# Banded attention: turning the softmax reciprocals with TensorE from broadcast columns instead of from a widened copy

## The chip, the cores and the metric

One core of one Trainium2 chip runs the whole program. The metric is the device time of one execution in microseconds, as a median of several executions. The engines that matter here are TensorE (PE in the rows; its weight loads are PEld), VectorE (DVE), ScalarE (ACT) and GpSimd (POOL). Each works through its own list of instructions in order and waits on semaphores for the others.

## The reference, cut to what matters

The program computes two layers. Each layer normalises x, runs an attention and a mixture of experts on the result, and adds both to x. Only the first layer's attention is touched: 4 sequences of 1024 tokens, 16 heads of 64, in blocks of 128 queries that see their own and the previous block of keys under a band.

```python
scores = jnp.einsum('bhnqd,bhnkd->bhnqk', qb, kcat) * scale
scores = jnp.where(valid[None, None], scores, jnp.asarray(-1e+30, scores.dtype))
attn = jax.nn.softmax(scores, axis=-1)
ctx = jnp.einsum('bhnqk,bhnkd->bhnqd', attn, vcat)
...
return merged @ Wo.T + bo
```

The kernel doesn't divide the probabilities. It sums the exponentials of each row, and multiplies the finished context by the reciprocal of that sum.

## The kernel before, in words

`banded_attention` handles the heads in four groups of four. A block is 128 queries of one group in one sequence: 8 blocks to a group and sequence, 32 to a sequence, 128 in all. The work is a software pipeline in steps, written out by hand and the same on every engine: at step s, TensorE makes the scores of block s, turns the probabilities of block s-1, sums the context of block s-2 and projects the output of block s-4. The projections of queries, keys and values for the next group lie between, by `units_at`: query and key units at the steps with s mod 8 of 4, 5, 0 and 1, values at 7 and 2, and none at 3 and 6. The last six steps of the last sequence have none either. A hardware loop runs over the sequences, with a first and a last part outside of it.

The order on each engine within step s:
- TensorE (lines 427 to 436): `score(s)`, the first unit, `project_out(s-4)`, `turn(s-1)`, the second unit, `context(s-2)`.
- VectorE (lines 502 to 511): the low parts of keys, `normalise(s-3)`, `invert(s-2)`, `mask_scores(s)`, `add_out(s-4)`, `keep_turned(s-1)`, then the rotation of projected units.
- ScalarE (lines 555 to 569): `keep_scale(s-3)`, the exponentials of two heads of block s, `keep_turned(s-1)`, the high parts of queries and keys, the exponentials of the other two heads, `keep_values`.
- GpSimd adds the rotated halves, splits queries, copies the normalised input of each sequence (line 326), and scatters rows for the experts.

The context of a block comes out of TensorE transposed: 128 rows are two heads of 64, the columns are queries. The reciprocals lie the other way, one for each query (row) and head (column), so they have to be turned and repeated over the 64 rows of their head. Before, VectorE takes the reciprocals of the four sums (line 483), waits for that, and copies each of the four 64 times into `wide`, 128 x 256 (line 486). TensorE turns the two halves of `wide` into columns 256 to 511 of bank 6 (line 405), and then sums the context into columns 0 to 255 (line 410): for each pair of heads, each half of the keys and each head of the pair one f32 matmul on half of the array's columns; the first block of a sequence has only one half of the keys. When all of it is summed, ScalarE copies the turned reciprocals from bank 6 into `scale` (line 553), and VectorE multiplies the context by it into `ctxT` (line 492). TensorE may touch bank 6 again after that: `context` waits for `ctxT_ready` of the block before, for both copies of the turned probabilities (`probT_act`, `probT_dve`), and for `wide_ready`.

The two score banks and the projections share two pairs of banks in turn. `begin` (line 337) makes each use wait until the use two places back is read: for scores that is VectorE's masking, for queries and keys its rotation, for values ScalarE's copy in `keep_values` (line 527).

Of the kernel before, what the change touches and what calls it, by code (L numbers as in the profile page):

```python
# [11 lines left out]
P = 128  # L12
# [4 lines left out]
NH, HD, W = 16, 64, 128  # L17
G, GH = 4, 4
# [16 lines left out]
ONE = 1  # L35
# [16 lines left out]
def count_from_one(nc, sem):  # L52


    made = []

    def make(name):
        made.append(sem(name))
        return made[-1]

    def start():
        with nc.Block() as block:
            @block.sync
            def _(sp):
                for semaphore in made:
                    sp.sem_inc(semaphore, ONE)

    return make, start
# [143 lines left out]
def banded_attention(nc, x, xnT, qkv_dram, wo, biases, cos, sin, mask, ident, scatter, sb, ps, sem, alone):  # L212
# [6 lines left out]
    sem, start = count_from_one(nc, sem)  # L219
# [8 lines left out]
    k_hi, k_lo = sb("a0_k_hi", [P, 2, S], F32R), sb("a0_k_lo", [P, 2, S], F32R)  # L228
    v = sb("a0_v", [P, TB, GH * HD])
    masked = sb("a0_masked", [P, 2, GH, 2 * W])  # L230
    negmax, rowsum, rinv = sb("a0_negmax", [P, 2, GH]), sb("a0_rowsum", [P, 4, GH]), sb("a0_rinv", [P, GH])
    prob, probT = sb("a0_prob", [P, 2, GH, 2 * W]), sb("a0_probT", [P, 2, 2 * GH, W])
    wide, scale, ctxT = sb("a0_wide", [P, 2, GH * HD]), sb("a0_scale", [P, 2, 2, W]), sb("a0_ctxT", [P, 2, 2, W])

    qk_loaded, v_loaded, xnb_ready = sem("a0_qk_loaded"), sem("a0_v_loaded"), sem("a0_xnb_ready")
    projected, rotated, qk_ready = sem("a0_projected"), sem("a0_rotated"), sem("a0_qk_ready")
# [1 line left out]
    v_projected, v_ready = sem("a0_v_projected"), sem("a0_v_ready")  # L238
    scored, masked_ready, prob_ready = sem("a0_scored"), sem("a0_masked_ready"), sem("a0_prob_ready")
    prob_turned, probT_act, probT_dve = sem("a0_prob_turned"), sem("a0_probT_act"), sem("a0_probT_dve")  # L240
    wide_ready, ctx_summed, scale_ready, ctxT_ready = sem("a0_wide_ready"), sem("a0_ctx_summed"), sem("a0_scale_ready"), sem("a0_ctxT_ready")
    out_ready, out_added, recip_done = sem("a0_out_ready"), sem("a0_out_added"), sem("a0_recip_done")

    NB = G * TB
# [50 lines left out]
    with nc.Block() as block:  # L295
# [39 lines left out]
        def _(pe):  # L335
            def program(b, stages, last):
# [58 lines left out]
                def context(m):  # L395
                    g, n = m // TB, m % TB
                    if n in (0, TB // 2):
                        pe.wait_ge(v_ready, ONE + b * 2 * G + 2 * g + (1 if n == 0 else 2))
                    pe.wait_ge(probT_act, ONE + b * NB + m + 1)
                    pe.wait_ge(probT_dve, ONE + b * NB + m + 1)  # L400
                    pe.wait_ge(ctxT_ready, ONE + b * NB + m)
                    pe.wait_ge(wide_ready, ONE + b * NB + m + 1)

                    for pair in range(2):
                        nc.tensor.transpose(ps[:, 6, 256 + pair * W:256 + (pair + 1) * W], wide[:, m % 2, pair * P:(pair + 1) * P], ident[:])
                    for pair in range(2):
                        for half in range(0 if n else 1, 2):
                            for odd in range(2):
                                h = 2 * pair + odd
                                ins = nc.tensor.matmul(ps[odd * HD:(odd + 1) * HD, 6, pair * W:(pair + 1) * W],  # L410
                                                       v[:, n - 1 + half, h * HD:(h + 1) * HD], probT[:, m % 2, 2 * h + half, :],
                                                       start=half == 0 or n == 0, stop=half == 1)
                    ins.then_inc(ctx_summed, 1)
# [13 lines left out]
                for s in stages:  # L427
                    if is_block(s, last):
                        score(s)
                    make(units_at(s, last)[0:1])  # L430
                    for stage, m in ((project_out, s - 4), (turn, s - 1)):
                        if is_block(m, last):
                            stage(m)
                    make(units_at(s, last)[1:])
                    if is_block(s - 2, last):
                        context(s - 2)
# [4 lines left out]
        def _(dve):  # L441
            def program(b, stages, last):
# [37 lines left out]

                def invert(m):
                    dve.wait_ge(prob_ready, ONE + (b * NB + m + 1) * GH)
                    nc.vector.reciprocal(rinv[:], rowsum[:, m % 4, :]).then_inc(recip_done, 1)
                    dve.wait_ge(recip_done, ONE + b * NB + m + 1)
                    dve.wait_ge(ctx_summed, ONE + b * NB + max(m - 1, 0))
                    nc.vector.tensor_copy(wide[:, m % 2, :].rearrange("p (h d) -> p h d", d=HD),
                                          rinv[:, :, None].to_broadcast([P, GH, HD])).then_inc(wide_ready, 1)

                def normalise(m):
                    dve.wait_ge(scale_ready, ONE + b * NB + m + 1)  # L490
# [11 lines left out]
                for s in stages:  # L502
                    for what, u in units_at(s - 2, last):
                        if what == "qk" and unit(u)[2]:
                            split_keys(u)
                    for stage, m in ((normalise, s - 3), (invert, s - 2), (mask_scores, s), (add_out, s - 4), (keep_turned, s - 1)):
                        if is_block(m, last):
                            stage(m)
                    for what, u in units_at(s, last):
                        if what == "qk":  # L510
                            rotate(u)
# [876 lines left out]
def build(nc, src, out):  # L1388
# [8 lines left out]
    with ExitStack() as held:  # L1397
# [27 lines left out]
        def flat(rows):  # L1425
# [11 lines left out]
        held = ExitStack()  # L1437
        scatter = Scatter(nc, "s0_", xn_all, plans[0], flat(rows_in[0]), TILES0 * P - 1, NT // (B * G), sb, sem, alone)
        banded_attention(nc, x, xnT, src["qkv0"], t["wo0"], t["bias0"], t["cos0"], t["sin0"], t["mask"], t["ident"],
                         scatter, sb, ps, sem, alone)  # L1440
        held.close()
# [114 lines left out]
```

## Time and profile before

| What | Value |
|---|---|
| median of 3 runs | 2411.04 us (2407.93 to 2412.28) |
| the profiled execution's own time | 2413.67 us |
| its span | 2411.9 us |
| TensorE busy in the span | 2020.5 us (84%) |
| VectorE busy | 1528.1 us (63%) |
| ScalarE busy | 1323.5 us (55%) |
| GpSimd busy | 579.1 us (24%) |

The span is the time from the first to the last instruction of the profiled execution. Busy times count from the start of an instruction to its end. Matmuls overlap, so their durations in sum are more than the time that TensorE was busy, and the distance of two starts says what a matmul takes of the engine's time. In a row that merges several instructions the time is from the first one's start to the last one's end. In square brackets stands how long the engine was idle before, and which instruction it waited for.

### The profile page before, as it was taken

The page shows a single profiled execution, that of the slowest core. Times are in us where ns is not written, and L with a number is a line of the kernel's source. Part 1 is how long each engine was busy: PE and PEld are TensorE (multiplying, and loading weights), DVE is VectorE, ACT ScalarE, POOL GpSimd, SP SyncE. Part 2 cuts the span into 40 slices and gives each one's busy share as a digit, 9 for nine tenths or more (in the row PEclk, how much of TensorE's full clock was granted, in tenths as well). Part 3 has the DMA queues.
Part 4 walks back from the last instruction along what each step waited for, and adds up shares of the span by engine and source line. Part 5 has one row for each costly group of instructions (what it writes and reads, how often), then busy time and mean ns, then how long its engine had stood idle before and what let it go on. Part 6 is the DMA issues. An engine that isn't in the chain of part 4 may idle for free. (4 is left out here: it accounts for less than half of the span.)

```text
span 2411.9 us, 44702 instructions
## 1 busy us (share of the span) xinstructions
PE 2020.5 (84%) x12912; PEld 1194.9 (50%) x12913; DVE 1528.1 (63%) x3338; ACT 1323.5 (55%) x3127; POOL 579.1 (24%) x624
## 2 busy tenths in 40 slices
PE   4599989989999979999224899999999999995991
PEld 4367666666767656666122333343343334332770
DVE  5588777877778752222354977877777787860332
ACT  1256556555655545656101376777677677774440
POOL 0333343433434311111555003000300210000115
PEclk6799999999999999999656799999999999998995
DMA  8000000000100011111210000000000000001112
GB/s 269 26 18 17 17 26 23 17 18 17 30 19 17 17 45 39 39 38 39 74 36 9 1 1 9 1 2 1 10 1 2 1 10 1 1 1 74 44 44 75
DMA packets 53803, 67.99 MB, mean 28 GB/s; under 512 B 9313, under 2 KB 42977, under 8 KB 52962
## 3 DMA queue, kind: packets, MB, share of 16 engines
q1 hardware_dynamic: 43618, 45.03, 5.9%
q0 software_dynamic: 9984, 20.47, 2.9%
q8 instruction: 104, 1.70, 0.3%
q14 instruction: 97, 0.79, 0.1%
HBM read 41.35 MB, written 24.12 MB: 27 GB/s over the span
## 5 line engine op out<-in xcount | busy, mean ns | idle before, releaser
L1256 DVE TENSOR_REDUCE a_halfmax<-ps 128x2 f32<-128x1024 f32 x512 | 601.6, 1220 | 133.8 <-PE ps L1143 131.9
L1366 ACT ACTIVATE a_probT<-ps 128x512 f32<-128x512 f32 x1024 | 544.7, 601 | 248.1 <-PE ps L1196 247.1
L1196 PE MATMUL ps<-a_qm,a_padded 64*128 64x512 f32 x1024 | 362.5, 446 | 28.5 <-ACT a_padded L1319 17.9
L536 ACT ACTIVATE a_prob<-a_masked,a_negmax 128x256 f32<-128x256 f32 (+1 forms) x512 | 249.2, 488 | 209.0 <-DVE a_negmax L467 209.0
L1196 PEld LDWEIGHTS ps<-a_qm,a_padded 64*128 64x128 f32 x1024 | 160.0, 186 | 328.9 <-ACT a_probT L1366 275.7
L1143 PE MATMUL ps<-a_padded,a_qs 64*128 64x512 f32 x1024 | 284.1, 475 | 44.4 <-DVE a_halfmax L1256 24.5
L357 PE MATMUL ps<-a_xnb,a_w_qk 128*128 128x512 f32 x512 | 257.2, 628 | 36.8 <-DMA a_w_qk<-in_qkv 19.8
L1206 PE MATMUL ps<-a_probT,a_vaug 128*32 128x512 f32 x2048 | 275.0, 609 | 0.7 <-ACT a_probT L1366 0.7
L316 POOL TENSOR_TENSOR a_qk<-a_rope 128x512 f32<-128x512 f32 x128 | 163.3, 1288 | 339.5 <-DVE a_rope L450 338.5
L809 POOL DMA_DIRECT2D rows_out<-e_y x120 | 64.7, 539 | 653.9 <-DVE e_y L894 316.8
L467 DVE CUSTOM_DVE_ANT_0 a_masked<-ps,mask 128x256 f32<-128x256 f32 (+1 forms) x512 | 176.8, 399 | 9.2 <-PE ps L380 9.2
L1143 PEld LDWEIGHTS ps<-a_padded,a_qs 64*128 64x128 f32 x1024 | 117.2, 192 | 126.7 <-DVE a_halfmax L1256 47.6
L889 DVE TENSOR_TENSOR e_h<-e_act_out,ps 128x512 f32<-128x512 f32 x76 | 52.3, 688 | 191.0 <-ACT e_act_out L862 191.0
L357 PEld LDWEIGHTS ps<-a_xnb,a_w_qk 128*128 128x128 f32 x512 | 90.3, 196 | 114.4 <-issue 72.3
L410 PE MATMUL ps<-a_probT,a_v 128*64 128x128 f32 x1920 | 133.1, 279 | 0.0
L479 DVE COPY a_probT<-ps 128x512 f32<-128x512 f32 (+1 forms) x128 | 83.7, 654 | 73.9 <-PE ps L390 73.7
L390 PE MATMUL ps<-ident,a_prob 128*128 128x128 f32 x960 | 127.1, 274 | 1.2 <-ACT a_prob L536 1.2
L842 PE MATMUL ps<-down,e_hT 128*128 x960 | 126.8, 275 | 0.0
L842 PEld LDWEIGHTS ps<-down,e_hT 128*128 128x128 f32 x960 | 116.8, 192 | 0.0
L410 PEld LDWEIGHTS ps<-a_probT,a_v 128*64 128x64 f32 x1920 | 102.2, 136 | 21.5 <-issue 21.5
L390 PEld LDWEIGHTS ps<-ident,a_prob 128*128 128x128 f32 x960 | 108.6, 141 | 4.3 <-ACT a_prob L536 1.6
L727 POOL DMA_INDIRECT rows_in<-s_xn,s_index x96 | 97.6, 1017 | 41.0 <-issue 24.2
(186 smaller groups left out, 3229.3 us busy)
## 6 DMA issues: line engine op xcount, KB each, us to landing
a_w_qk<-in_qkv SPq DMA_DIRECT2D x16, 512.0 KB, 3.6
e_xt<-rows_in SPq DMA_DIRECT2D x120, 64.0 KB, 1.8
rows_out<-e_y POOLq DMA_DIRECT2D x120, 64.0 KB, 1.8
rows_in<-n_zeros SPq DMA_DIRECT2D x1, 4864.0 KB, 28.9
up<-in_up SPq DMA_DIRECT2D x2, 2048.0 KB, 14.4
down<-in_down SPq DMA_DIRECT2D x2, 2048.0 KB, 7.4
rows_in<-n_zeros SPq DMA_DIRECT2D x1, 2816.0 KB, 38.6
x<-in_x SPq DMA_DIRECT2D x8, 256.0 KB, 5.6
```

The costliest lines, as they stand in the source:

```text
L316: nc.gpsimd.tensor_tensor(qk[:, u % NQK, :], rope[:, u % 2, 0, :], rope[:, u % 2, 1, :], ALU.add).then_inc(qk_ready, 1)
L357: ins = nc.tensor.matmul(banks[:, half, :], w_qk[:, at:at + P], xnb[:, tokens(c)], start=True, stop=True)
L390: ins = nc.tensor.transpose(ps[:, 4 + h // 2, (h % 2) * 256 + half * W:(h % 2) * 256 + (half + 1) * W], prob[:, m % 2, h, half * W:(half + ...
L410: ins = nc.tensor.matmul(ps[odd * HD:(odd + 1) * HD, 6, pair * W:(pair + 1) * W], v[:, n - 1 + half, h * HD:(h + 1) * HD], probT[:, m % 2, ...
L467: nc.vector.tensor_tensor_reduce(masked[:, m % 2, h, keys(m)], score_view(m, last)[:, h % 2, h // 2, keys(m)], mask[:, keys(m)], -(HD ** - ...
L536: nc.scalar.activation(prob[:, m % 2, h, keys(m)], masked[:, m % 2, h, keys(m)], ACT.Exp, bias=negmax[:, m % 2, h:h + 1], scale=-1.0, accu ...
L842: ins = nc.tensor.matmul(ps[:, 6 + j, 0:D], hT[:, 1 - j, f * P:(f + 1) * P], row(w_down, down_of * FB + f), start=f == 0, stop=f == FB - 1 ...
L1143: ins = nc.tensor.matmul(banks[:, j, :], qs[rows, k % 2, t * P:(t + 1) * P], padded[rows, k % G, pair, c * CH:(c + 1) * CH], start=True, s ...
L1196: nc.tensor.matmul(line_bank(n), padded[rows, k % G, HEADS[i] % 2, kt * P:(kt + 1) * P], qm[rows, k % 2, qc * CH:(qc + 1) * CH], start=Tru ...
L1206: ins = nc.tensor.matmul(SUMS[head * SH:(head + 1) * SH, :], vaug[:, kt, (k % G) * GH + head, :], probT[:, (step * GH + i) % NPB, :], star ...
L1256: nc.vector.tensor_reduce(halfmax[:, k % 2, t, pair::2, c], banks, AX.X, ALU.max, negate=True).then_inc(dve_free, 1)
L1366: nc.scalar.activation(probT[:, u % NPB, :], line_bank(n), ACT.Exp, scale=HD1 ** -0.5).then_inc(line_free, 1)
```

## The change

`wide` and its semaphore are gone. The reciprocals get two buffers and are signalled by `recip_done` alone, after a wait for the context of two blocks back. TensorE takes each head's column of reciprocals, repeated 64 times by a stride of zero, as the stationary operand and the identity as the moving one: four f32 matmuls of 128 rows by 64 columns, each into the 64 rows of its head, in place of two transposes.

```diff
--- before.py
+++ after.py
@@ -228,9 +228,9 @@
     k_hi, k_lo = sb("a0_k_hi", [P, 2, S], F32R), sb("a0_k_lo", [P, 2, S], F32R)
     v = sb("a0_v", [P, TB, GH * HD])
     masked = sb("a0_masked", [P, 2, GH, 2 * W])
-    negmax, rowsum, rinv = sb("a0_negmax", [P, 2, GH]), sb("a0_rowsum", [P, 4, GH]), sb("a0_rinv", [P, GH])
+    negmax, rowsum, rinv = sb("a0_negmax", [P, 2, GH]), sb("a0_rowsum", [P, 4, GH]), sb("a0_rinv", [P, 2, GH])
     prob, probT = sb("a0_prob", [P, 2, GH, 2 * W]), sb("a0_probT", [P, 2, 2 * GH, W])
-    wide, scale, ctxT = sb("a0_wide", [P, 2, GH * HD]), sb("a0_scale", [P, 2, 2, W]), sb("a0_ctxT", [P, 2, 2, W])
+    scale, ctxT = sb("a0_scale", [P, 2, 2, W]), sb("a0_ctxT", [P, 2, 2, W])
 
     qk_loaded, v_loaded, xnb_ready = sem("a0_qk_loaded"), sem("a0_v_loaded"), sem("a0_xnb_ready")
     projected, rotated, qk_ready = sem("a0_projected"), sem("a0_rotated"), sem("a0_qk_ready")
@@ -238,7 +238,7 @@
     v_projected, v_ready = sem("a0_v_projected"), sem("a0_v_ready")
     scored, masked_ready, prob_ready = sem("a0_scored"), sem("a0_masked_ready"), sem("a0_prob_ready")
     prob_turned, probT_act, probT_dve = sem("a0_prob_turned"), sem("a0_probT_act"), sem("a0_probT_dve")
-    wide_ready, ctx_summed, scale_ready, ctxT_ready = sem("a0_wide_ready"), sem("a0_ctx_summed"), sem("a0_scale_ready"), sem("a0_ctxT_ready")
+    ctx_summed, scale_ready, ctxT_ready = sem("a0_ctx_summed"), sem("a0_scale_ready"), sem("a0_ctxT_ready")
     out_ready, out_added, recip_done = sem("a0_out_ready"), sem("a0_out_added"), sem("a0_recip_done")
 
     NB = G * TB
@@ -399,10 +399,12 @@
                     pe.wait_ge(probT_act, ONE + b * NB + m + 1)
                     pe.wait_ge(probT_dve, ONE + b * NB + m + 1)
                     pe.wait_ge(ctxT_ready, ONE + b * NB + m)
-                    pe.wait_ge(wide_ready, ONE + b * NB + m + 1)
-
+                    pe.wait_ge(recip_done, ONE + b * NB + m + 1)
                     for pair in range(2):
-                        nc.tensor.transpose(ps[:, 6, 256 + pair * W:256 + (pair + 1) * W], wide[:, m % 2, pair * P:(pair + 1) * P], ident[:])
+                        for odd in range(2):
+                            nc.tensor.matmul(ps[odd * HD:(odd + 1) * HD, 6, 256 + pair * W:256 + (pair + 1) * W],
+                                             rinv[:, m % 2, 2 * pair + odd:2 * pair + odd + 1].to_broadcast([P, HD]), ident[:],
+                                             start=True, stop=True)
                     for pair in range(2):
                         for half in range(0 if n else 1, 2):
                             for odd in range(2):
@@ -480,11 +482,8 @@
 
                 def invert(m):
                     dve.wait_ge(prob_ready, ONE + (b * NB + m + 1) * GH)
-                    nc.vector.reciprocal(rinv[:], rowsum[:, m % 4, :]).then_inc(recip_done, 1)
-                    dve.wait_ge(recip_done, ONE + b * NB + m + 1)
                     dve.wait_ge(ctx_summed, ONE + b * NB + max(m - 1, 0))
-                    nc.vector.tensor_copy(wide[:, m % 2, :].rearrange("p (h d) -> p h d", d=HD),
-                                          rinv[:, :, None].to_broadcast([P, GH, HD])).then_inc(wide_ready, 1)
+                    nc.vector.reciprocal(rinv[:, m % 2, :], rowsum[:, m % 4, :]).then_inc(recip_done, 1)
 
                 def normalise(m):
                     dve.wait_ge(scale_ready, ONE + b * NB + m + 1)
```

## Rows read from the trace of the kernel before

**Rows 1.** The page: busy time of each engine, share of the span, instructions.

```profile
PE 2020.5 (84%) x12912; PEld 1194.9 (50%) x12913; DVE 1528.1 (63%) x3338; ACT 1323.5 (55%) x3127; POOL 579.1 (24%) x624
```

**Rows 2.** Stage table of the attention: span, then PE, PEld, DVE, ACT, POOL, clock, DMA.

```profile
240.00:480.00 240.00, 223.08 (x1758) 161.04 (x1758) 185.03 (x563) 136.93 (x428) 98.01 (x90) 0.99 0.07 21
480.00:720.00 240.00, 224.03 (x1780) 163.60 (x1781) 183.19 (x565) 137.63 (x430) 95.10 (x88) 0.97 0.07 21
```

**Rows 3.** TensorE's waits, 60 to 975 us: waited for, total us, times, longest.

```profile
PE ps L405 <- DVE a_wide L486: 17.6, 17, 1.1
PE ps L357 <- ACT a_v L527: 11.5, 13, 1.0
PE ps L357 <- POOL a_xnb L326: 4.9, 3, 1.9
```

**Rows 4.** Groups of VectorE's instructions, 60 to 975 us: busy us, mean ns, idle before.

```profile
L486 DVE COPY a_wide<-a_rinv 128x256 f32<-128x256 f32 x128 | 72.5, 567 | 4.7
```

**Rows 5.** Single lines: durations in ns, least, median and most, first and last start.

```profile
L486 DVE COPY a_wide<-a_rinv x128: 293/328/1393, 110.5 to 882.7; 128x256 f32<-128x256 f32 x128
...
L316 POOL TENSOR_TENSOR a_qk<-a_rope x128: 1251/1277/1344, 85.9 to 852.5; 128x512 f32<-128x512 f32 x128
...
L186 PEld LDWEIGHTS ps<-wo,bias x16: 192/333/333, 13.7 to 16.9; 128*128 128x128 f32 x16
```

**Rows 6.** Order of time, TensorE, 500 to 516 us: start, us, instruction.

```profile
500.07 0.60 PE L390 MATMUL ps<-ident,a_prob 128*128 128x128 f32 x4
...
506.74 1.04 PE L390 MATMUL ps<-ident,a_prob 128*128 128x128 f32 x8
...
507.61 0.38 PE L405 MATMUL ps<-ident,a_wide 128*128 128x128 f32 x2
...
507.93 0.66 PE L410 MATMUL ps<-a_probT,a_v 128*64 128x128 f32 x8
...
512.52 1.09 PE L410 MATMUL ps<-a_probT,a_v 128*64 128x128 f32 x16
```

**Rows 7.** Order of time, the chain ahead of step 3's context, 507 to 513 us.

```profile
507.38 0.59 ACT L545 COPY a_probT<-ps 128x512 f32<-128x512 f32 x1 [0.55 <-PE ps L390]
...
510.79 0.37 ACT L553 COPY a_scale<-ps 128x256 f32<-128x256 f32 x1
...
511.20 0.42 DVE L492 TENSOR_TENSOR a_ctxT<-ps,a_scale 128x256 f32<-128x256 f32 x1 [1.39 <-ACT a_scale L553]
...
511.54 0.17 DVE L483 RECIPROCAL a_rinv<-a_rowsum 128x4 f32<-128x4 f32 x1
...
511.74 0.30 DVE L486 COPY a_wide<-a_rinv 128x256 f32<-128x256 f32 x1
...
512.18 0.41 PE L405 MATMUL ps<-ident,a_wide 128*128 128x128 f32 x2 [1.04 <-DVE a_wide L486]
```

**Rows 8.** Order of time, step 7 into step 0, 486 to 491 us.

```profile
486.77 1.04 PE L390 MATMUL ps<-ident,a_prob 128*128 128x128 f32 x8
...
488.20 0.56 ACT L545 COPY a_probT<-ps 128x512 f32<-128x512 f32 x1
...
489.66 0.99 ACT L527 COPY a_v<-ps 128x1024 f32<-128x1024 f32 x1
...
490.70 1.55 PE L357 MATMUL ps<-a_xnb,a_w_qk 128*128 128x512 f32 x3 [0.83 <-ACT a_v L527]
```

**Rows 9.** Order of time, two of the last six blocks, 867 to 872 us.

```profile
867.39 0.29 DVE L486 COPY a_wide<-a_rinv 128x256 f32<-128x256 f32 x1
...
867.60 0.42 DVE L467 CUSTOM_DVE_ANT_0 a_masked<-ps,mask 128x256 f32<-128x256 f32 x1
...
867.83 0.41 PE L405 MATMUL ps<-ident,a_wide 128*128 128x128 f32 x2
...
871.97 0.41 PE L405 MATMUL ps<-ident,a_wide 128*128 128x128 f32 x2
```

## The prediction, made before the changed kernel ran

> **What bounds the kernel now.** The banded attention runs from about 60 to 886 us, a third of the span, and all of the change lies in it. I read the page's busy shares first [rows 1], then the stage tables [rows 2], the table of waits of TensorE [rows 3], and then single stretches in order of time. In the steady stretches TensorE is busy 223 to 224 of 240 us, VectorE 183 to 185, ScalarE 137 [rows 2]. The reader is to see that TensorE is close to full, while VectorE, from which work is taken, has a quarter of its time free. TensorE works in order, so only what it waits for can be won, and in the attention two waits recur: 17 for `wide` (17.6 us) and 13 for the values that ScalarE copies (11.5 us) [rows 3]. A third, for the batch's input from GpSimd, comes three times, 4.9 us.
>
> I number the steps of a group of eight blocks by s mod 8. The wait for `wide` stands at step 3 (no projection there to fill TensorE), 16 times, and once at the last block. The wait for the values stands at step 0, where the projection needs the banks that the values of step 7 still hold.
>
> **What TensorE does now for the scale, and what it will do.** Two transposes per block. A transpose is one instruction: eight take 1.04 us and four 0.60, so one is 0.11 us and two are 0.22 [rows 6]. The change puts four f32 matmuls there, of 128 rows by 64 columns, moving 128 columns. The before kernel has that very shape: at the first block of a sequence the context loop issues four such matmuls, pair by pair and odd by odd, each started and stopped alone. The row shows eight instructions for them, 0.66 us, and sixteen for eight matmuls, 1.09 us [rows 6]. So an f32 matmul is two instructions, the two column halves run side by side, and eight instructions more cost 0.43 us: four slots of 0.11. The added time per block is 0.43 - 0.22 = 0.21 us. No row shows a stationary operand of one repeated column beside a moving identity. The nearest one, the biases broadcast to 128 columns, loads in 192 ns at the least, and its eight matmuls are sixteen instructions too [rows 5], so I see no surcharge. The bounds: 0 below (if the matmuls cost no more than the two transposes; less than these two slots they can't be, as the identity still streams through both pairs), and 0.66 above (the halves one after another: 8 x 0.11 - 0.22). I take 0.21, from the nearest row.
>
> The array's change from 128 to 64 columns now stands behind the transposes: 0.32 us from their start to the next line's, of which 0.22 are the two themselves, so 0.10 [rows 6]. It moves ahead of the new matmuls and is paid once, as before.
>
> **What goes on VectorE.** 128 copies, 72.5 us, 567 ns in the mean [rows 4]. The reciprocal stays at its place behind `normalise`. It now waits for `ctx_summed` of two blocks back, which `normalise` has in effect waited for just before: nothing new. ScalarE's exponent waits for a reciprocal four blocks back: nothing. On TensorE the wait for `recip_done` stands where that for `wide_ready` stood, with the same context matmuls behind it. On VectorE's own account the copy costs nothing, since VectorE isn't full. What it gives is latency: at step 3 the reciprocal ends at 511.71 and the copy at 512.04, and TensorE starts at 512.18 [rows 7], so 0.33 us.
>
> The copies last 293 ns at the least and 328 in the median but up to 1393, while GpSimd's additions keep to 1251 to 1344 [rows 5]: where the two meet, VectorE pays. The Trainium skill (SBUF — State Buffer, "Who interferes with whom") says that the engine that issues first holds the shared ports for its whole instruction and the other blocks, so GpSimd would be freed as well. By the rows it has under 0.1 us per addition to gain; by the rule a whole copy of 0.29 us at each of the three batch starts, 0.9 us off the sum below. I leave it out.
>
> **The sum**, over 128 blocks:
> - TensorE's added work: 128 x 0.21 = +26.9 us.
> - The wait for the values: -11.5. From step 3 TensorE comes later by 0.1 (step 3, where the array's change falls into the wait) and 4 x 0.21, so 0.94 us at step 0, against a wait of 11.5 / 13 = 0.88. The wait is eaten up if ScalarE's copy is no later than now. That copy follows the turned probabilities, which ScalarE takes at 488.20 [rows 8]; TensorE has turned the first four by about 0.60 behind 486.77, where the eight begin, and that moves by 0.1 + 3 x 0.21 to 488.10. So ScalarE isn't held up, by 0.1 us.
> - The wait for `wide`, the copy's part: 16 x 0.33 = -5.3.
> - Step 2's added 0.21 falls inside the rest of that wait, which ScalarE's chain sets: from 507.38 it works without a gap to the scale's copy at 510.79, and VectorE follows [rows 7]; its start hangs on transposes that lie ahead of step 2's context. 16 x 0.21 = -3.4. At step 3 itself the array's change is hidden: 16 x 0.11 = -1.8.
> - The last six blocks have no projections, and TensorE waits for the chain in each. They come every 4.14 us; the copy holds the next masking by 0.21 us (867.39 to 867.60) [rows 9]. Each gets 0.21 shorter instead of longer: 6 x 0.42 = -2.5.
> - At three batch starts the wait for GpSimd's copy follows a projection ahead of step 3, so step 3's gain is lost there: 3 x (0.33 - 0.10) = +0.7.
>
> Together +3.1 us: about +0.15 per group of eight that is not disturbed, where 6 x 0.21 + 0.10 stand against 0.88 + 0.33. The profiled execution took 2413.67 us (span 2411.92), 2.63 over the median; on the median the forecast is 2411.04 + 3.1 = 2414.1 us. A measurement of this kernel can tell about 0.2%, 4.8 us, from no change, so this is no change with a lean to slower.
>
> **Rivals.**
> - *The values' wait moves along* (slower). ScalarE's copy waits for TensorE's transposes, and the margin above is 0.1 us. Once a block costs over 0.24 us more, 488.20 is passed and the copy follows TensorE; the wait of 0.88 then stays. Price 11.5 us: 2425.6. For it: the margin is thin, and a wait set by TensorE itself can't be eaten by TensorE. Against: the exponents ahead also start earlier without the copy.
> - *VectorE and ScalarE set more of the pace* (faster). For it: the last blocks run at the chain's pace, and a copy held by GpSimd is far longer than 0.21. Against: only 17 of 128 contexts show a wait for `wide`. With nothing added on TensorE the sum is 16 x 0.33 + 6 x 0.21 - 0.7 = 5.9, and about half of the values' wait, 5.7 (the masking ahead of those exponents comes earlier by one or two copies): -11.6, 2399.4.
> - *The halves don't run side by side* for these operands, since both stream the same identity: 0.66 per block. 128 x 0.66 = 84.5, less 11.5, 5.3, 16 x 0.66 + 1.8 at steps 2 and 3, about 1.8 at the end, plus 0.7: +54, 2465. The Trainium skill (TensorE: Matmul & The Clock Gate, "The mechanism" in the part on packing) says that weight loads overlap matmuls in flight only where the row groups differ. Here all 128 rows are used, and the sixteen in 1.09 us [rows 6] already run closer than that rule would let them. The chance is small.
>
> **Chances and range.** The forecast 0.60 (2409 to 2420), the values' wait moving along 0.20, faster 0.15, halves in turn 0.05. The range 2402 to 2427 takes in the forecast, the second case and the upper part of the third. Under 2406.2 lie most of the faster case and a little of the forecast: 0.18. Over 2415.9 lie the second and fourth and some 0.15 of the forecast's upper half: 0.40. Between: 0.42.
>
> **What would show it.** Right: 1024 instructions of the new line at 64 columns, with eight to a block in some 0.43 us; TensorE's wait for ScalarE's values (11.5 us) almost gone; a wait at step 3 that stays, now for the reciprocal, near 1.04 - 0.33 - 0.21 = 0.5 us; the last blocks 0.2 us closer; VectorE less busy by 72 us. TensorE's waits shrinking by some 20 us while the attention ends within 5 us of where it did is the forecast in one line. Wrong: a slot other than 0.11, a values' wait that stays near 0.88, or a new wait of TensorE in the steps that show none now.

## The result, and the profile after

The changed kernel takes 2406.16 us (median of 20 runs, 2402.78 to 2408.79) against 2411.03 us before (20 runs, 2407.93 to 2413.43): ratio 0.9981, 95% interval 0.9974 to 0.9987. It is about 5 us faster, where 3.1 us slower was forecast. The profiled execution took 2407.68 us, its span is 2406.0.

The page's busy times, after (as [rows 1]):

```profile
PE 2038.1 (85%) x13680; PEld 1217.2 (51%) x13681; DVE 1462.1 (61%) x3210; ACT 1326.1 (55%) x3127; POOL 578.4 (24%) x624
```

The stage table, after (as [rows 2]):

```profile
240.00:480.00 240.00, 231.11 (x2032) 170.03 (x2032) 167.00 (x531) 139.24 (x434) 100.28 (x92) 0.99 0.07 21
480.00:720.00 240.00, 232.43 (x2027) 171.37 (x2026) 167.16 (x536) 140.91 (x439) 94.67 (x88) 0.99 0.07 21
```

VectorE loses 16 to 18 us in each 240, TensorE gains 8: the work went where the diff says. The groups of instructions of the new matmuls and of the reciprocal (as [rows 4]):

```profile
L405 PE MATMUL ps<-ident,a_rinv 128*64 128x128 f32 x1024 | 84.1, 285 | 11.0 <-DVE a_rinv L486 11.0
...
L486 DVE RECIPROCAL a_rinv<-a_rowsum 128x4 f32<-128x4 f32 x128 | 21.5, 168 | 0.3
```

TensorE's waits from 130 to 870 us (waited for, total us, times, longest). First the kernel before. Its first three lines answer to [rows 3], whose window is wider; the last is one that the forecast did not use:

```profile
PE ps L405 <- DVE a_wide L486: 15.7, 15, 1.1
PE ps L357 <- ACT a_v L527: 11.5, 13, 1.0
PE ps L380 <- issue: 11.0, 4, 3.1
PE ps L357 <- POOL a_xnb L326: 4.9, 3, 1.9
```

And after:

```profile
PE ps L405 <- DVE a_rinv L486: 9.7, 15, 0.7
PE ps L380 <- issue: 5.6, 2, 2.9
PE ps L357 <- DVE a_negmax L469: 4.4, 3, 1.5
```

The wait for the values is gone and that for the scale has shrunk, both as forecast. But the wait called "issue", in which nothing that the profile shows is missing, has halved from four to two. It lies at the two places where TensorE's loop over the sequences jumps back. Before, in order of time (start, us, instruction, idle before it):

```profile
339.61 0.33 PE L380 MATMUL ps<-a_k_hi,a_q_hi 64*128 64x128 f32 x2 [3.11 <-issue]
339.77 0.28 PE L380 MATMUL ps<-a_k_hi,a_q_lo 64*128 64x128 f32 x1
342.38 0.47 PE L380 MATMUL ps<-a_k_hi,a_q_lo 64*128 64x128 f32 x1 [2.34 <-issue]
...
343.63 3.78 PE L357 MATMUL ps<-a_xnb,a_w_qk 128*128 128x512 f32 x4
```

And after:

```profile
338.25 0.33 PE L380 MATMUL ps<-a_k_hi,a_q_hi 64*128 64x128 f32 x2 [2.73 <-issue]
338.40 0.28 PE L380 MATMUL ps<-a_k_hi,a_q_lo 64*128 64x128 f32 x2
...
339.39 3.29 PE L357 MATMUL ps<-a_xnb,a_w_qk 128*128 128x512 f32 x4
```

What moves meanwhile is TensorE's own code. This is the DMA view of the kernel before, 335 to 343 us (queue, kind: packets, MB, share):

```profile
q8 instruction: 2, 0.03, 1.9%
q14 instruction: 4, 0.03, 1.3%
```

Queue 8 moves pieces of 16,384 bytes. Its pieces go with TensorE's instructions: 25,825 matmuls and weight loads and 104 pieces in the whole span before, 27,361 and 109 after, which is one piece for about 250. One starts at 336.56 us, at the jump, and the next only at 339.92, when the first matmuls of the loop have begun: three matmuls of line 380 after the first wait TensorE stands still again. So the first piece seems to hold only a few instructions of the loop, its entry lying close ahead of a piece's end. After the change the second piece starts at 338.56 and no second wait follows.

### The profile page after: what moved, and what is told of

Its sections match the earlier page's. It is cut to its first block and busy times, and to the rows that moved or that the text cites. A ratio compares the mean times of both kernels' runs of the same rounds, so it can differ in the third digit from the quotient of the medians.

```text
span 2406.0 us, 46109 instructions
## 1 busy us (share of the span) xinstructions
PE 2038.1 (85%) x13680; PEld 1217.2 (51%) x13681; DVE 1462.1 (61%) x3210; ACT 1326.1 (55%) x3127; POOL 578.4 (24%) x624
## 5 line engine op out<-in xcount | busy, mean ns | idle before, releaser
L316 POOL TENSOR_TENSOR a_qk<-a_rope 128x512 f32<-128x512 f32 x128 | 161.9, 1276 | 325.9 <-DVE a_rope L452 324.9
L412 PE MATMUL ps<-a_probT,a_v 128*64 128x128 f32 x1920 | 127.1, 273 | 0.0
L491 DVE TENSOR_TENSOR a_ctxT<-ps,a_scale 128x256 f32<-128x256 f32 x128 | 54.4, 425 | 94.5 <-ACT a_scale L552 94.5
L412 PEld LDWEIGHTS ps<-a_probT,a_v 128*64 128x64 f32 x1920 | 109.7, 137 | 0.0
```

The lines of the kernel that those rows point to most:

```text
L316: nc.gpsimd.tensor_tensor(qk[:, u % NQK, :], rope[:, u % 2, 0, :], rope[:, u % 2, 1, :], ALU.add).then_inc(qk_ready, 1)
```

## Where the time went, by steps

I take the start of each block's first scale matmul (line 405) and add up the distances, for the kernel before and after. The forecast, by its own terms, gave +0.10 at step 4, +0.21 at steps 5, 6, 7, 1 and 2, -0.67 at step 0 (+0.21 where no wait for the values stands, as at the jumps) and -0.33 at step 3.

| Part of the attention | forecast | traces, after less before |
|---|---|---|
| 115 plain steps | +3.3 | 683.61 - 681.61 = +2.00 |
| two steps over the jump back | +0.4 | (11.66 + 11.82) - (15.50 + 16.16) = -8.18 |
| three batch starts | +1.0 | 26.51 - 28.20 = -1.69 |
| first two blocks | -0.1 | 36.06 - 37.75 = -1.69 |
| last six steps | -1.3 | 21.72 - 23.57 = -1.85 |
| whole attention | +3.3 | 791.4 - 802.8 = -11.4 |

The distances give +3.3 where the forecast's own adding gave +3.1. Two rows can't be read as the change's work. Of the batch starts in the trace before, the third (10.66) falls in a stretch at a granted clock of 0.58 (668.30 to 671.30 us); at the 8.5 of the undisturbed starts the row would be +0.5, not -1.69. The first two blocks vary by more than a microsecond under the same attention: 36.6 to 38.3 us in the traces with that of before, 36.1 to 37.5 with that of after. Behind the attention the trace after is 5.5 us longer than the one before.

## The experiments

Theory P: the changed work costs about what was forecast, and the gain is one of place. Each context has 12 instructions more, so the loop's entry lies 72 instructions further in TensorE's code (six contexts stand ahead of it), elsewhere in its piece. Rival W: the gain is that of the changed work itself.

The table gives, for each kernel: its median, and from its one trace a plain group of eight blocks (sum of the median steps), the three batch starts, the two steps over the jump back, the last six steps, the attention from the first projection to the last scale, and the rest of the span behind it, in us.

| Kernel | time | group | batch starts | jump back | last six | attention | behind |
|---|---|---|---|---|---|---|---|
| before | 2411.0 | 47.91 | 9.05 8.49 10.66 | 15.50 16.16 | 23.57 | 802.8 | 1528.8 |
| after | 2406.2 | 48.00 | 8.87 8.81 8.83 | 11.66 11.82 | 21.72 | 791.4 | 1534.3 |
| again | 2405.1 | 48.00 | 8.87 8.82 8.82 | 11.61 11.96 | 21.72 | 791.5 | 1530.4 |
| halves | 2414.4 | 48.58 | 8.58 8.52 8.51 | 9.96 9.93 | 23.66 | 798.7 | 1532.3 |
| copy_gone | 2395.0 | 46.75 | 8.79 8.75 8.75 | 16.30 16.20 | 21.77 | 782.6 | 1529.7 |
| copy_back | 2416.4 | 48.49 | 11.99 8.77 8.81 | 9.98 13.01 | 23.47 | 803.8 | 1530.8 |
| tiny256 | 2410.5 | 47.91 | 9.04 8.48 8.48 | 14.64 15.89 | 23.58 | 798.2 | 1526.0 |
| tiny72 | 2409.6 | 47.90 | 10.71 8.48 8.47 | 13.41 13.11 | 23.57 | 797.1 | 1526.6 |
| tiny184 | 2413.6 | 48.00 | 8.86 8.83 8.83 | 15.72 15.25 | 21.72 | 800.4 | 1531.1 |
| after_64 | 2406.5 | 48.01 | 9.96 8.82 10.38 | 13.60 12.24 | 21.73 | 796.8 | 1533.4 |
| before_128 | 2416.9 | 47.91 | 10.44 8.49 8.48 | 11.50 11.64 | 23.58 | 792.9 | 1531.3 |
| before_128c | 2420.5 | 47.90 | 12.83 13.25 13.02 | 11.86 12.00 | 23.56 | 806.1 | 1532.7 |
| before_unroll | 2403.1 | 47.90 | 10.69 8.43 8.93 | 7.91 7.92 | 23.56 | 787.1 | 1534.8 |
| unroll_pe | 2400.1 | 48.00 | 8.81 8.77 11.99 | 7.23 7.23 | 21.71 | 785.8 | 1530.3 |

Plain groups repeat within 0.02 us, the other columns don't. The times come from several sessions, in which the kernel before took 2410.3 to 2413.2 us; those of before_128, after_64 and before_unroll stand against 2413.2, and before_128c is a single run.

**Moving the code, first try.** Padding of 128x128 matmuls with one moving column, in stretches where TensorE is idle:

```diff
+            if top == 2:
+                for _ in range(18):        # 64 in the control, 46 in the kernel after
+                    nc.tensor.matmul(ps[:, 7, 0:1], tri[:], tri[:, 0:1], start=True, stop=True)
```

> The kernel before, with 64 one-column matmuls (256 TensorE instructions) put behind the first router's matmuls, where TensorE is idle for some 20 us. Everything behind them lies 256 instructions further, a whole chunk of 16384 bytes at 64 bytes each, so each loop's entry lies at the same place of a chunk as before. This is the control for the padding itself. Theory P (the 5 us come from where the attention loop's entry lies in a chunk of TensorE's code) and rival W (they come from the changed work itself) both expect the time of before, 2411.0, within 1 us, and two waits for code at each of the two back-edges (3.1 and 2.3 us before).

> The kernel before, with 18 one-column matmuls (72 instructions) in the same idle stretch ahead of the attention, and 46 (184 instructions) in TensorE's idle stretch ahead of the experts, so that only the attention's code is moved, by as much as the change moved the loop's entry (6 contexts of 12 more instructions each), and all later code lies as before by whole chunks. Theory P: the second wait at each back-edge (2.3 us, and the slow restart behind it) goes, about 3.1 and 3.6 us, so 2404.3 (2402.5 to 2406.5). Rival W: 2411.0, within 1 us, with the waits at the back-edges as they were or worth nothing.

> The kernel after the change, with 46 one-column matmuls (184 instructions) ahead of the attention and 18 (72) ahead of the experts, so that the loop's entry lies a whole chunk behind where it lay before the change, and the later code is moved by a whole chunk. Theory P: two waits at each back-edge again, 6.7 us more than the changed kernel's 2406.2, so about 2412.9 (2410.5 to 2414.5), which is the kernel before or slightly slower. Rival W: 2406.2 within 1 us.

Measured 2427.16, 2419.19 and 2417.97 us (before: 2411.28 in these runs), all three outside what either theory wanted. The padding overran the idle stretches: the first projection came 13.1 us late with 256, 5.5 us late with 184, and the first expert tile 9.5 us late with the 184 behind the attention in pad72. Inside the traces the steps did as P says (jump back 12.05 and 13.05 in pad72, 14.83 and 15.31 in back184), but the times need a correction, so I repeated it with padding of one row by one column, `tri[0:1, 0:1]`:

> The control again with cheaper padding: the kernel before with 64 matmuls of one row by one column (256 instructions) ahead of the attention. The earlier padding of 128x128 weights took 0.213 us an instruction and delayed the attention by 13.1 us; these should end inside the idle 20 us, so the first projection starts at 80.3 us as before. Theories P and W: 2411.0 within 1.5 us, two waits for code at each back-edge (steps of 15.5 and 16.2 us before).

> The kernel before with its attention's code moved by 72 instructions and the later code by 256 in all, with the cheap padding, so that neither idle stretch is overrun. Theory P: 2411.0 less the 4.8 to 6.5 us that the steps at the back-edges fell by in the trace of the kernel with the dear padding, 2405.3 (2404 to 2407). Rival W: 2411.0.

> The changed kernel with its attention's code moved by 184 instructions, so that the loop's entry lies where it lay before the change, and the later code by 256 in all, with the cheap padding. Theory P: 6.7 us more than the changed kernel, 2412.9 (2411 to 2414.5). Rival W: 2406.2.

> The changed kernel once more, for a second trace of the same code. Where the first trace lay 5.2 us behind the kernel before between the first expert tile and the end (1519.2 us against 1514.0): if that is the change's doing, 1519 again; if it is spread of the later stages, anywhere from 1514 to 1519. The attention's steps should repeat within 0.05 us, the back-edges (11.66, 11.82) within 1 us; the whole 2406.2.

Control 2410.49 us, ratio to before 1.0006 (0.9995 to 1.0016): padding alone costs nothing that can be told. The changed kernel again 2405.12, and its second trace spends 1515.3 us from the first expert tile to the end, not 1519: spread. With its loop's entry at the old place it takes 2413.63, 8.5 us more: P's forecast, and W falls. Its waits, 130 to 870 us, are four again:

```profile
PE ps L380 <- issue: 10.5, 4, 3.4
PE ps L405 <- DVE a_rinv L486: 9.8, 15, 0.7
PE ps L357 <- DVE a_negmax L469: 4.4, 3, 1.5
```

Against before (2410.29 in these runs) this kernel's ratio is 1.0013 (1.0005 to 1.0022): at the old place the change costs 3.1 us. But tiny72 missed: 2409.56, where P wanted 2405.3, ratio 1.0001 (0.9989 to 1.0014). Its two waits are gone and the steps over the jump back fell by 4.0 against the control, yet its trace loses 1.4 us in the first two blocks and 1.7 at a batch start.

**Other places.** So the place had to have a second effect, or was worth less than I thought.

> The kernel before with its attention's code 128 instructions further (and 128 more ahead of the experts). One wait for code at each back-edge. If the place is worth what the traces say: 2405.5 (2404 to 2407.5). If the result with 72 was the rule: 2409.5 to 2410.5.

> The changed kernel with its attention's code 64 instructions further (and 192 more ahead of the experts): still one wait at each back-edge, so 2405.5 within 1.5 us (the place without a second wait gives the gain wherever it is). If padding as such costs time: more than 2408.

> The kernel before with its attention's code 128 instructions further, once more, for a second trace. If its time is near 2405: steps at the back-edges of 11.5 and 11.6 us and the attention at 793 us again. If near 2417, 10 us more at a place that the stretches of the trace name: at the back-edges, 5 us each, the place of the code would be worth nothing in most runs; at a batch start or behind the attention, the place keeps its 8 us and something else varies.

> The same kernel a third time, with the same two readings: near 2405 it repeats the first trace, near 2417 it names the stretch that holds the other 10 us.

after_64 came out as expected, 2406.52. before_128 did not: 2416.88, though its trace, of its fastest run, shows the attention at 793 us. The two further traces are of slower runs (2417.5 and 2420.53), and both name the stretch: the jump back keeps most of its gain (13.24 and 11.62, 11.86 and 12.00), and every batch start is 2.4 to 5.2 us longer than in the control. There TensorE's projection waits for GpSimd's copy, and that for the landing of a scatter that GpSimd has issued. before_128c at its second batch start:

```profile
463.25 0.99 POOL L730 DMA_INDIRECT rows_in<-s_xn,s_index  x1 [0.30 <-issue]
467.73 1.04 POOL L326 COPY a_xnb<-xnT 128x1024 f32 x1 [3.50 <-DMA rows_in<-s_xn,s_index]
...
468.90 3.78 PE L357 MATMUL ps<-a_xnb,a_w_qk 128*128 128x512 f32 x4 [3.35 <-POOL a_xnb L326]
```

The changed kernel at its second batch start:

```profile
458.09 0.98 POOL L726 DMA_INDIRECT rows_in<-s_xn,s_index  x1 [0.30 <-issue]
461.02 1.04 POOL L326 COPY a_xnb<-xnT 128x1024 f32 x1 [1.95 <-DMA rows_in<-s_xn,s_index]
...
462.18 1.98 PE L357 MATMUL ps<-a_xnb,a_w_qk 128*128 128x512 f32 x4 [1.43 <-DVE a_negmax L469]
```

The copy comes 1.95 us behind the issue's end there, and 3.50 in before_128c. The DMA view shows what lies between: GB/s in 40 slices of 0.0675 us, from 0.9 us behind the start of that step's scale matmuls. A packet's bytes are booked where it starts. Here is before_128c, 464.11 to 466.81 us:

```profile
GB/s 0 0 0 0 0 0 243 0 0 0 425 364 121 0 0 0 0 0 0 0 0 0 0 0 0 0 0 61 0 0 0 0 0 0 0 0 0 0 0 0
...
q8 instruction: 1, 0.02, 3.3%
```

And the changed kernel, 459.22 to 461.92:

```profile
GB/s 0 0 0 0 0 0 425 425 121 0 0 0 0 0 0 0 243 0 0 0 0 0 0 0 0 0 0 0 0 0 0 0 0 0 0 0 0 0 0 0
...
q8 instruction: 1, 0.02, 2.9%
```

The slice with 243 is the piece of code, those from 425 on are the scatter's rows, 16 packets of 4096 bytes that run side by side. In the changed kernel they have landed when the code comes. In before_128c the code comes first, in one packet, and one packet of the scatter (the 61) starts 1 us behind the other fifteen, just as the code's packet ends. That the two share one DMA engine is the likely reading; the trace does not name the engines. In 20 traces with 60 batch starts this is so in 15: the last of the 16 packets starts within 0.03 us of the end of a piece of code, 0.4 to 1.4 us behind the rest. In the other 45 the 16 start together. tiny72 has it once, pad72 once, after_64 twice, the traces of before_128 in 7 of 9 places, the first two traces of the changed kernel never: there the code comes 2.0 to 2.5 us behind the scale's start, after the scatter at 1.5. What the wait costs in the end hangs on TensorE's clock behind it. The stretch of the projection (us, busy times, granted clock, DMA) in before_128c and, at the same batch start, in the kernel before:

```profile
468.90:472.50 3.60, 3.60 (x5) 1.53 (x6) 0.00 (x0) 0.00 (x0) 0.00 (x0) 0.50 0.00 0
```

```profile
466.70:468.40 1.70, 1.70 (x4) 0.79 (x5) 1.58 (x9) 1.09 (x4) 0.00 (x0) 1.00 0.02 5
```

At 0.50, the lower level of 1.2 GHz, the four matmuls take 3.78 us instead of 1.98.

**One part of the change at a time.** TensorE's part (the copy stays, its 64 columns are the stationary operand):

```diff
-  nc.tensor.transpose(ps[:, 6, ...], wide[:, m % 2, pair * P:(pair + 1) * P], ident[:])
+  for odd in range(2):
+      nc.tensor.matmul(ps[odd * HD:(odd + 1) * HD, 6, ...], wide[:, m % 2, (2 * pair + odd) * HD:...], ident[:], ...)
```

> TensorE's part of the change alone: the kernel before with its copy on VectorE, but the two turns of the widened columns are four matmuls with the identity (64 columns of the copy as the stationary operand), so TensorE's instructions are those of the changed kernel one for one and its code lies at the same place. Theory P: against the kernel with 72 instructions of padding (about 2404.3) TensorE's added work 128 x 0.21 = 26.9 less the hidden parts (wait for the values 11.5, second step 3.4, step 3's mode change 1.8) = 10 us, so about 2414; VectorE's copy then is worth 8 us (2406.2 against 2414). Rival W, with the placement worth nothing: 2411 + 10 = 2421.

Measured 2414.38, the expected number, but in part by luck: its base of 2404.3 for the moved code without the change measured 2409.56 in tiny72. Against that trace the group grew by 0.68 us, 11 over 16 groups, as the 10 forecast; the steps over the jump back were 6.6 us shorter in this trace. VectorE's part (no copy, `wide` set to 1.0 once), and the change with an idle copy put back behind the reciprocal:

> VectorE's part of the change alone: the kernel before without the widening copy; TensorE makes its two turns as before, but from columns that hold 1.0 from the start, so the output is not divided by the row sums (that part is left out), and it waits for the reciprocal. TensorE's code lies as before, so two waits for code at each back-edge. Theory by steps: step 3 from 4.57 to about 3.96 (4.17 less the 0.21 of added work), step 0 from 7.92 to about 7.35 (the wait for the values, 0.88, ends earlier by the copy's 0.57), the last six blocks from 4.14 to 3.67, the others as before: 13 x 1.2 + 2.8 + 1.7 at the start = 20 less, 2391 (2386 to 2396). Rival, that VectorE's relief is worth the same 8 us as between TensorE's part alone (2414.4) and the whole change (2406.2): 2403.

> The changed kernel with VectorE's widening copy put back behind the reciprocal, into a buffer of its own that nobody reads; TensorE is unchanged and waits for the reciprocal alone. It asks how the copy cost TensorE time. If only through the wait for its result (step 3 of each group of eight, 4.17 us now, 4.47 with TensorE's part of the change alone): 2406.2 within 1 us. If only by filling VectorE, so that the masks behind it come later: steps 3 and 0 as with TensorE's part alone (4.47 and 7.47), last blocks 4.14 instead of 3.88, 2414.4. I expect both: step 3 stays at 4.17, step 0 returns to 7.47 and the last six blocks to 4.14, so 2406.2 + 13 x 0.24 + 1.6 = 2411 (2409 to 2413). The rival that the copy was worth nothing and the whole gain is placement: 2406.2.

copy_gone took 2395.03, 15.7 less than before in these runs (2410.7), 4 us more than expected and inside its range; the rival's 2403 falls. A group is 1.16 us shorter, and the wait for the values is gone without any work added on TensorE (130 to 870 us):

```profile
PE ps L407 <- DVE a_rinv L486: 11.5, 16, 0.7
PE ps L380 <- issue: 11.4, 4, 3.3
...
PE ps L357 <- ACT a_v L527: 0.3, 2, 0.2
```

copy_back took 2416.4, 5 us over what I expected and outside the range. Step 3 stayed at 4.16 and step 0 went to 7.48, as said, but step 4 lost 0.24 too (7.56 against 7.32), and one batch start met a load of code (11.99). So the copy costs mainly by filling VectorE, +0.5 a group and 1.8 in the last six steps, and only at step 3 by its result.

**No jump at all.** TensorE's loop written out, in the kernel after and before:

```diff
-        with engine.Fori(0, B - 1) as b:
-            program(b, LOOP, False)
+        if engine is nc.tensor:
+            for b in range(B - 1):
+                program(b, LOOP, False)
+        else: ...
```

> The changed kernel with TensorE's loop over batches written out three times (the same matmuls in the same order, no jump back), the other engines looping as before. Theory P: the remaining wait for code at the two back-edges (2.7 us each) and the restart at half clock behind it go, so the two steps fall from 11.66 and 11.82 to about 7.23: 9.0 less, 2397.2 (2395 to 2400). Rival: the other engines' code loading at their own back-edges comes next and holds TensorE there: half of it stays, 2401 to 2404. Rival, no effect of code: 2406.2.

> The same with VectorE's and ScalarE's loops over batches written out too. If TensorE's own code loading is all that the back-edges cost: the time of the kernel with TensorE's loop alone written out, within 1 us. If the others' loading comes next: that kernel's time less what its two steps still lie above 7.23 us.

> The changed kernel with TensorE's loop written out, again, beside the kernel before with the same. Without any place of code in it the difference of the two is the change itself: by the forecast's sum (+3.1) this one is 3 us slower; by the plain steps of the traces (115 plain steps +2.1, last six blocks -1.85, start -1.7, three batch starts -0.7, two former back-edge steps -1.4) it is 3.5 us faster; 2400 by the earlier run.

> The kernel before with TensorE's loop over batches written out three times. Its two steps at the back-edges (15.5 and 16.2 us) should fall to 7.93, 15.8 us less. If the place of the code is worth what the traces say: 2410.5 less 15.8, 2395 (2393 to 2399; the changed kernel with the same lost 9.0 in its trace's steps and 6.1 in its time). If it is worth half of that or less in time: 2402 or more.

unroll_pe took 2400.07 and 2399.55 us, ratios 0.9962 (0.9949 to 0.9975) and 0.9940 (0.9925 to 0.9955): the fastest version here that computes the whole, about 6 us under the changed kernel. Both former jump steps are plain (7.23), so the other engines' loading was not next; writing their loops out too gave nothing more (2401.12). 3 of the 9 us came back: a load of code now meets the scatter at the third batch start (11.99 in both traces). before_unroll took 2403.13, the 2402 or more of its second reading: its jump steps fell to 7.9 as well, but only 10 of 15.8 us show in the time (2413.2 before in these runs). Its trace has 10.69 at the first batch start, where no load of code meets the scatter, and a long stretch behind the attention.

## Why the prediction was wrong, point by point

- *A slot of 0.11, four more to a block*: right. Steps 5, 6, 7, 1 and 2 grew by 0.21 to 0.23 each; 1024 instructions at 64 columns, and the halves run side by side. At group level this is 47.91 to 48.00 us, so the rival by which VectorE and ScalarE set more of the pace (2399.4) is not what made the kernel faster.
- *The values' wait is eaten up*: right in its sum (11.5 to nothing; step 0 -0.70 against -0.67), and safer than I thought. TensorE's part alone brings it to 2.8, VectorE's alone to 0.3; the margin of 0.1 us on which the first rival stood was not the only one. The exponents ahead came earlier: in the median of 12 steps ScalarE takes the turned probabilities 1.44 us behind the start of the turns before and 0.64 after.
- *The copy's part of the wait at step 3*: -0.40 against -0.33, and the wait that stays is 0.65 us, not 0.5. From the scale's copy on ScalarE to the matmul it took 1.39 us before [rows 7], and takes 506.74 to 507.82, 1.08, after:

```profile
506.74 0.37 ACT L552 COPY a_scale<-ps 128x256 f32<-128x256 f32 x1
...
507.48 0.17 DVE L486 RECIPROCAL a_rinv<-a_rowsum 128x4 f32<-128x4 f32 x1
...
507.82 0.66 PE L405 MATMUL ps<-ident,a_rinv 128*64 128x128 f32 x8 [0.65 <-DVE a_rinv L486]
```

- *The last six*: four of them 3.88 us instead of 4.14 [rows 9], -0.26 against -0.21.
- *The three batch starts, +0.7*: undisturbed they are 8.8 us against 8.5, as the forecast's distances have it, but undisturbed they often aren't.
- *The signs*: VectorE is less busy by 66.0 us, not 72. TensorE's waits from 130 to 870 us shrink by 23 us, of which 5.4 are the waits for "issue" that the forecast had left out; and the attention ends 11.4 us earlier, where the forecast allowed 5.
- *The ports shared with GpSimd, left out*: rightly, but where the two meet it is VectorE that waits to the end. All 63 copies of the kernel before that start while GpSimd adds (61) or makes its copy at a batch start (2) end 0.15 us behind it; the other 65 take 0.29 to 0.33 us. One of them, start and duration, with the first of two additions ending at about 505.20 and the copy at 505.36:

```profile
503.92 2.56 POOL L316 TENSOR_TENSOR a_qk<-a_rope 128x512 f32<-128x512 f32 x2
...
504.62 0.74 DVE L486 COPY a_wide<-a_rinv 128x256 f32<-128x256 f32 x1
```

  The Trainium skill's hold for a whole instruction (SBUF — State Buffer, "Who interferes with whom") agrees with these rows, with GpSimd in front. By that rule GpSimd had little to gain here, and the prediction's 0.9 us was read from it for the wrong side. GpSimd's three copies at the batch starts last 1.03 to 1.04 us in both traces, and its additions, after (least, median, most in ns; before [rows 5]), are at most 1292 ns instead of 1344, and in the mean 1276 instead of 1288.

```profile
L316 POOL TENSOR_TENSOR a_qk<-a_rope x128: 1253/1276/1292, 85.8 to 843.0; 128x512 f32<-128x512 f32 x128
```

- *The failed step is the sum's first term.* It priced the 12 instructions more per context at what they take in the array, and at nothing for the room that they take in TensorE's code. The row that spoke for it, four waits for "issue" of 11.0 us, stands in the same view as [rows 3], and I passed it over because no producer is named in it. The Trainium skill (Runtime: NRT & Kernel Launch, "Instruction fetch mechanics") says that code is fetched in blocks of 16 KiB, ahead only along the straight line, and that a taken branch to code outside the blocks at hand has to wait for its target's block. The traces agree: 16,384 bytes a packet, 2.6 to 3.4 us at each jump back, no such wait at these steps where the loop is written out. Moving the code by 256 instructions leaves the steps over the jump where they were, within 1.0 us. The second wait, of 2.1 to 2.6 us, is the entry's place: it stands at both jumps in each of the six traces with the entry at the old place and in none of the others. In time, the changed kernel loses 8.5 us when its entry is put back there (2405.12 to 2413.63). This is the term that the sum lacked.

With the entry at its old place the change costs what the sum said: tiny184 against before, +3.1 us (1.2 to 5.3). The new place then gave 8.5 us back, and this is the 5 us gain. Part of the agreement is luck. The attention of tiny184 is 2.2 us longer than the control's (plain steps +2.1, jumps +0.4, batch starts +0.5, last six -1.9), and 1.0 of that lies in the first two blocks, which the sum did not have.

The 8.5 us are not the price of the second wait alone, and not a price that every kernel gets. In the kernel before, the same move of 72 instructions took away the second waits too and gave nothing in time (tiny72). In its trace a load of code met the scatter at a batch start (+1.7 us against the control) and the first two blocks took 1.4 us more; in the changed kernel the code came behind the scatter. Moving the code moves both effects, and only the second wait was the same in every trace of a place.

Two things stay open. With TensorE's loop written out in both, the changed kernel is 3.6 us the faster, not 3.1 the slower. That is the 3.5 expected from the steps, but not by these steps: the attentions differ by 0.3 us in the traces (787.1 and 786.8; 785.8 in the earlier run of the changed kernel), the rest lies behind it. And behind the attention the same later code takes 1526.0 to 1534.8 us from trace to trace in the table; whether the change has a part in that (1534.3 and 1530.4 for two traces of the changed kernel) can't be told. One source of it is TensorE's clock at the second layer's experts. Two rows of one tile in the first trace of the changed kernel (the two matmuls take 1.91 us, at a granted clock of 0.50) and in the second (1.02, at 1.00):

```profile
2225.85 0.47 PE L825 MATMUL ps<-ident,e_xt 128*128 128x128 f32 x1
2226.12 1.91 PE L828 MATMUL ps<-up,e_xT 128*128 x2
```

```profile
2223.20 0.33 PE L825 MATMUL ps<-ident,e_xt 128*128 128x128 f32 x1
2223.37 1.02 PE L828 MATMUL ps<-up,e_xT 128*128 x2
```

## What to carry to other kernels

An edit inside a loop, or ahead of one, moves the code, and where TensorE jumps back the entry's place among the 16,384-byte pieces was worth more in the changed kernel (8.5 us) than the work that was edited (3.1 us): look for waits without a producer at the back-edges first, and write a loop of few turns out. Before crediting a gain of a few microseconds to the edit, pad the code so that the entry lies where it was. A result that is carried by such a place can vanish with the next edit: 184 instructions of padding took this one away (2413.63 us).

## What the runs showed of the hardware beyond that

- A load of code goes with a delay of another queue's transfer: the scatter's last packet comes 0.4 to 1.4 us later, in 15 of 60 places as a piece of code ends. Up to 5 us were lost at that step, where TensorE went on at a granted clock of 0.50 behind it (13.25 us in before_128c, 8.48 in the control).
- A wait of 2.7 us at the jump is followed by full clock in one kernel and by a stretch at half clock in another. Below are halves after its wait (four projections 1.99 us) and the changed kernel (3.29 us), with the granted clock as the last number but two:

```profile
342.30:344.00 1.70, 1.70 (x6) 0.85 (x5) 0.93 (x8) 0.88 (x4) 0.00 (x0) 1.00 0.00 0
```

```profile
338.90:342.50 3.60, 3.60 (x10) 1.74 (x9) 0.93 (x8) 0.88 (x4) 0.00 (x0) 0.56 0.00 0
```

- A reciprocal column repeated 64 times with a stride of zero loads in 132 to 138 ns in the trace after, beside the matmuls in flight, and the sixteen matmul instructions of a context behind it, of the same shape, take 1.04 to 1.07 us.
